# One list of 48 units over four batches for a shared-and-routed expert stage

## The diff under test

The four batches of 12 units become one list of 48 units, on all engines. PE runs the hidden products two units ahead of the down product. The router of batch b+1 stands after unit 9 of batch b on PE, its sigmoid after unit 11 on ACT and its gates after unit 11 on DVE; the gates have two buffers. The four shared down products of a batch accumulate in one PSUM bank and are added to x by one DVE instruction of 512 columns in place of four times four of 128. The preparation steps stand after the down product in place of before it. The down products are fp32 before and after.

```diff
-            hidden(0)
-            for u in range(U):
-                if u + 1 < U:
-                    hidden(u + 1)
-                if U * b + u in STEPS2:
-                    pe_prep_step(pe, 2, STEPS2[U * b + u])
-                down(u)
-                if u == (5 if f == 2 else 4) and nx:
-                    pe.wait_ge(s["sp"], b + 1)
-                    pe_norm(pe, nx)
...
         def pe_f1(pe):
-            def pe_batch(b, m, nx):
-                pe_router(pe, 1, b)
-                pe_units(pe, 1, b, U1, 2, wdown1, whid1, nx)
-            batches(pe, 3, pe_batch)
+            s = F[1]
+
+            def hidden(g):
+                b, u = divmod(g, UN1)
+                if u == 0:
+                    pe.wait_ge(N["xl"], turn_of(3, b) + 1)
+                if g >= 2:
+                    pe.wait_ge(s["aa"], g - 1)
+                for i in range(2):
+                    wh, wl = whid1(u, i, fh), whid1(u, i, fl)
+                    o = bank((2 * g + i) % 4)
+                    nc.tensor.matmul(o, wh, xh[:, b, :], start=True, stop=False)
+                    nc.tensor.matmul(o, wh, xl[:, b, :], start=False, stop=False)
+                    nc.tensor.matmul(o, wl, xh[:, b, :], start=False, stop=True).then_inc(s["h"], 1)
+
+            def down(g):
+                u = g % UN1
+                pe.wait_ge(s["aa"], g + 1)
+                if u in (0, *range(4, UN1)) and slot(g) >= 2:
+                    pe.wait_ge(s["yo"], slot(g) - 1)
+                for q in range(QT):
+                    last = nc.tensor.matmul(bank(5 + slot(g) % 2, 128, off=128 * q), prod1[g % 2][:, 128 * q:128 * q + 128], wdown1(u),
+                                            start=u == 0 and q == 0 or u >= 4, stop=u >= 3, skip_group_check=u < 4)
+                last.then_inc(s["xo"], 1)
+
+            pe_router(pe, 1, 0)
+            hidden(0)
+            hidden(1)
+            for g in range(G1):
+                b, u = divmod(g, UN1)
+                if g + 2 < G1:
+                    hidden(g + 2)
+                down(g)
+                if g in STEPS2:
+                    pe_prep_step(pe, 2, STEPS2[g])
+                if u == 6 and norm_in1(b):
+                    pe.wait_ge(s["sp"], b + 1)
+                    pe_norm(pe, norm_in1(b))
+                if u == 9 and b < B - 1:
+                    pe_router(pe, 1, b + 1)
...
+            scores(0)
+            for g in range(G1):
+                b, u = divmod(g, UN1)
+                act.wait_ge(s["h"], 2 * g + 1)
+                if g >= 2:
+                    act.wait_ge(s["aa"], g - 1)
+                nc.scalar.activation(hb[g % 2], bank((2 * g) % 4), ACT.Silu).then_inc(s["gt"], 1)
+                if u == 8 and norm_in1(b):
+                    act_norm(act, norm_in1(b))
+                if u == 11 and b < B - 1:
+                    scores(b + 1)
+                if g - 2 in STEPS2:
+                    act_prep_step(act, 2, STEPS2[g - 2])
...
+            def product(g):
+                dve.wait_ge(s["gt"], g + 1)
+                dve.wait_ge(s["h"], 2 * g + 2)
+                if g >= 2:
+                    dve.wait_ge(s["xo"], g - 1)
+                nc.vector.tensor_tensor(prod1[g % 2], hb[g % 2], bank((2 * g + 1) % 4), ALU.mult).then_inc(s["aa"], 1)
...
+                if u == 3:
+                    xb = x[:, b, :, :].rearrange("p q d -> p (q d)")
+                    last = nc.vector.tensor_tensor(xb, o, xb, ALU.add)
...
+            choose(0)
+            for g in range(G1):
+                b, u = divmod(g, UN1)
+                product(g)
+                if g >= 2:
+                    add(g - 2)
...
+                if u == 11 and b < B - 1:
+                    choose(b + 1)
+            for g in range(G1 - 2, G1):
+                add(g)
```

More of the change, by code:

```diff
@@ L1625, in build @@
         r0 = sems("r0_", "rt sel rte ch lp")
-        r0d = sems("r0d_", "sb hs kh kl o")
+        r0d = sems("r0d_", "sb hs o")
+        hid = sems("hid_", "hi lo")
         CHAIN0 = 12
@@ L1664, in down @@
             def down(b):
-                pe.wait_ge(r0d["kl"], b + 1)
+                pe.wait_ge(hid["lo"], b + 1)
                 if b >= 2:
@@ L1699, in act_f0 @@
                 act.wait_ge(r0d["hs"], 2 * b + 2)
-                nc.scalar.activation(kept_h[b], hs0[b % 2], ACT.Copy).then_inc(r0d["kh"], 1)
+                nc.scalar.activation(kept_h[b], hs0[b % 2], ACT.Copy).then_inc(hid["hi"], 1)
             act_norm(act, norm_of(2, 0))
@@ L1784, in hidden_kept @@
                     if b >= 2 and g == 0:
-                        dve.wait_ge(r0d["kl"], b - 1)
+                        dve.wait_ge(hid["lo"], b - 1)
                     nc.vector.tensor_tensor(hs0[b % 2][:, g, :], G0[:, b, g, :], bank(2 * (b % 2) + g), ALU.mult).then_inc(r0d["hs"], 1)
             def hidden_low(b):
-                dve.wait_ge(r0d["kh"], b + 1)
-                nc.vector.tensor_tensor(kept_l[b], hs0[b % 2], kept_h[b], ALU.subtract).then_inc(r0d["kl"], 1)
+                dve.wait_ge(hid["hi"], b + 1)
+                nc.vector.tensor_tensor(kept_l[b], hs0[b % 2], kept_h[b], ALU.subtract).then_inc(hid["lo"], 1)
             def residual(b):
@@ L1859, in dve_gated_add @@
[L1859 to L1871, removed]
@@ L1878, in whid1, with slot, norm_in1 @@
             return fw(1, off, 128, part)
+        UN1 = len(U1)
+        G1 = B * UN1
+        prod1 = [hb[8], hb[9]]
+        def slot(g):
+            b, u = divmod(g, UN1)
+            return 9 * b + max(u - 3, 0)
+        def norm_in1(b):
+            return (norms(3, b) or [None])[0]
         def wdown1(u):
@@ L1890, in act_f1, with scores @@
         def act_f1(act):
             s = F[1]
-            U = len(U1)
-            def act_batch(b, m, nx):
+            def scores(b):
+                if b:
+                    act.wait_ge(s["c"], CHAIN1 * b)
                 act.wait_ge(s["lg"], b + 1)
                 nc.scalar.activation(sc_[:, :, 0:8], bank(7, 32).rearrange("p (q e) -> p q e", e=8), ACT.Sigmoid).then_inc(s["sp"], 1)
[L1896 to L1904, removed]
@@ L1905, in act_f1 @@
-            batches(act, 3, act_batch)
+            scores(0)
[11 more added lines that the diff above has]
+                    act_prep_step(act, 2, STEPS2[g - 2])
@@ L1907, in pool_f1 @@
+            for g in (G1 - 2, G1 - 1):
+                if g in STEPS2:
+                    act_prep_step(act, 2, STEPS2[g])
         def pool_f1(pool):
-            U = len(U1)
             pool_prep(pool, 2)
[L1910 to L1917, removed]
@@ L1918, in pool_f1 @@
-            batches(pool, 3, pool_batch)
+            for g in range(G1):
+                b, u = divmod(g, UN1)
+                if u == 3 and norm_in1(b):
+                    pool_rstd(pool, norm_in1(b))
+                if u == 9 and norm_in1(b):
+                    pool_low(pool, norm_in1(b))
+                if g - 2 in STEPS2:
+                    pool_prep_step2(pool, STEPS2[g - 2])
+            for g in (G1 - 2, G1 - 1):
+                if g in STEPS2:
+                    pool_prep_step2(pool, STEPS2[g])
@@ L1920, in dve_f1, with gates1, choose @@
+        CHAIN1 = 7
         def dve_f1(dve):
             s = F[1]
[L1922 to L1925, removed]
+            def gates1(b):
+                return gates[:, :, 8 * (b % 2):8 * (b % 2) + 8]
+            def choose(b):
+                link, n = chainer(dve, s["c"], b, CHAIN1)
                 dve.wait_ge(s["sp"], b + 1)
@@ L1928, in dve_batch @@
                 dve_rank(dve, link, 1, sb_[:, :, 0:8], T1, T2)
[L1929 to L1951, removed]
+                link(nc.vector.tensor_tensor(gates1(b), sc_[:, :, 0:8], rank[:, :, 0:8], ALU.mult))
+                assert n[0] == CHAIN1, n[0]
+            def product(g):
[4 more added lines that the diff above has]
+                nc.vector.tensor_tensor(prod1[g % 2], hb[g % 2], bank((2 * g + 1) % 4), ALU.mult).then_inc(s["aa"], 1)
@@ new lines, in add @@
+            def add(g):
+                b, u = divmod(g, UN1)
+                if u < 3:
+                    return
+                dve.wait_ge(s["xo"], g + 1)
+                if u > 3:
+                    dve.wait_ge(s["yo"], slot(g))
+                o = bank(5 + slot(g) % 2)
+                if u == 3:
+                    xb = x[:, b, :, :].rearrange("p q d -> p (q d)")
+                    last = nc.vector.tensor_tensor(xb, o, xb, ALU.add)
+                else:
+                    for q in range(QT):
+                        xq = x[:, b, q, :]
+                        last = nc.vector.scalar_tensor_tensor(xq, o[:, 128 * q:128 * q + 128], gates1(b)[:, q, U1[u][1]:U1[u][1] + 1],
+                                                              xq, ALU.mult, ALU.add)
+                last.then_inc(s["yo"], 1)
+                if u == UN1 - 1:
+                    dve.wait_ge(s["yo"], slot(g) + 1)
+                    nc.vector.memset(rsm[:, :, 3:4], 0.0).then_inc(done, 1)
@@ new lines, in dve_f1 @@
+            choose(0)
```

(13 more changed lines are left out.)

## The program it belongs to

```python
    xf = x.reshape(-1, d)                      # 2048 rows of 128 (layer-normed)
    shared = jax.nn.silu(xf @ shared_w1.T) * (xf @ shared_w2.T) @ shared_w3.T   # hidden 512
    scores = jax.nn.sigmoid(xf @ router_w.T)   # 8 experts
    _, top_idx = jax.lax.top_k(scores + expert_bias, TOP_K)    # TOP_K = 2
    mask = jax.nn.one_hot(top_idx, N_EXPERTS, dtype=xf.dtype).sum(axis=-2)
    gates = scores * mask
    h12 = jnp.einsum('td,ehd->teh', xf, w12)
    h1, h2 = jnp.split(h12, 2, axis=-1)
    h = jax.nn.silu(h1) * h2 * gates[:, :, None]
    routed = jnp.einsum('teh,edh->td', h, w3)  # each expert: hidden 128
    return (shared + routed).reshape(b, s, d)
```

## Baseline

| | |
|---|---|
| median of 3 runs | 1372.34 us (1368.47 to 1372.52) |
| profiled execution, its own time | 1371.43 us |
| span of the profiled execution | 1369.6 us |
| PE busy | 1133.0 us (83%) |
| DVE busy | 871.9 us (64%) |
| ACT busy | 717.6 us (52%) |
| POOL busy | 641.0 us (47%) |
| fp32 down matmuls (L1845) | 51.0 us, 384 instructions |
| their share of the chain that ended last | 3% |

### Profiler output for the unedited kernel

How to read it: one execution, slowest core, us unless ns; L and a number is a source line. 1 busy time by engine, 2 the same in 40 slices (tenths; PEclk the granted TensorE clock), 3 DMA queues, 4 the chain that set the end, 5 groups by cost and what they waited for, 6 DMA issues and landing times.

```text
span 1369.6 us, 25794 instructions
## 1 busy us (share of the span) xinstructions
PE 1133.0 (83%) x9924; PEld 711.4 (52%) x9924; DVE 871.9 (64%) x2253; ACT 717.6 (52%) x1442; POOL 641.0 (47%) x644
## 2 busy tenths in 40 slices
PE   4578989989997998987999867768888878888766
PEld 2235555655654544544666634435554446656666
DVE  3667666777447964554678744458778854564497
ACT  2256656667774313344445344546776745555355
POOL 2145665656774723444222234524454644454266
PEclk9599999999997969999899978979999979999888
DMA  5000000000003000000000000010000000000000
GB/s 177 1 1 28 15 14 15 15 20 22 28 2 76 2 0 1 1 1 1 14 1 1 1 1 1 1 31 1 1 1 1 1 1 1 1 1 2 1 9 25
DMA packets 9350, 17.76 MB, mean 13 GB/s; under 512 B 5005, under 2 KB 5731, under 8 KB 8893
## 3 DMA queue, kind: packets, MB, share of 16 engines
q1 hardware_dynamic: 9228, 16.12, 4.1%
HBM read 14.52 MB, written 1.05 MB: 11 GB/s over the span
## 4 chain that ended last, share of the span: by engine, by line
PE 56%; DVE 26%; POOL 8%; ACT 4%; issue 4%; SPq 1%; DMA 0%; POOLq 0%; DVEq 0%; ACTq 0%
POOL P L1025 4%; DVE xn L266 3%; PE ps L989 3%; DVE mx L747 3%; PE ps L1845 3%; PE ps L2002 3%; PE ps L1991 2%; PE ps L1992 2%; DVE mx L1183 2%; PE ps L1993 2%; DVE work L1765 2%; PE ps L1174 2%; PE ps L1245 2%; POOL rstd L282 2%; PE ps L1248 2%
## 5 line engine op out<-in xcount | busy, mean ns | idle before, releaser
L1025 POOL TENSOR_TENSOR P<-P 128x512 bf16<-128x512 f32 (+1 forms) x304 | 352.8, 1176 | 313.7 <-ACT P L1010 312.6
L1007 ACT ACTIVATE P<-ps 128x512 bf16<-128x512 f32 (+1 forms) x272 | 162.0, 596 | 99.4 <-PE ps L1248 31.3
L1010 ACT ACTIVATE P<-ps 128x512 f32<-128x512 f32 (+1 forms) x272 | 161.7, 594 | 31.3 <-POOL P L1025 31.3
L1183 DVE TENSOR_REDUCE mx<-ps 128x1 f32<-128x589 f32 x128 | 96.9, 767 | 78.4 <-PE ps L1177 76.8
L747 DVE TENSOR_REDUCE mx<-ps 128x6 f32<-128x462 f32 x144 | 80.0, 580 | 76.4 <-PE ps L733 41.1
L266 DVE TENSOR_SCALAR xn<-x,mv,rstd 128x128 f32<-128x128 f32 x128 | 69.9, 607 | 24.9 <-POOL rstd L282 24.7
L2201 POOL TENSOR_SCALAR work<-work 128x512 f32<-128x512 f32 x36 | 35.0, 972 | 96.1 <-DVE work L2159 96.1
L2239 PE MATMUL ps<-fh,xh 128*128 128x128 bf16 x256 | 50.2, 235 | 15.8 <-DVE x L2368 12.8
L1174 PE MATMUL ps<-work,xh 128*128 128x512 bf16 x128 | 51.9, 409 | 11.5 <-DVE mx L1183 10.6
L2082 ACT ACTIVATE work<-ps,cols 128x512 f32<-128x512 f32 x72 | 47.4, 688 | 21.1 <-PE ps L1993 20.6
L844 PE MATMUL ps<-V,P 128*128 128x27 bf16 (+2 forms) x320 | 32.6, 175 | 30.4 <-POOL P L1025 30.2
(11 more groups left out here) (438 smaller groups left out, 3828.5 us busy)
## 6 DMA issues: line engine op xcount, KB each, us to landing
work<-in_fw SPq DMA_DIRECT2D x12, 439.0 KB, 3.4
pw<-in_pw SPq DMA_DIRECT2D x1, 3008.0 KB, 11.3
attn<-in_selB SPq DMA_DIRECT2D x4, 308.0 KB, 3.7
x<-in_x SPq DMA_DIRECT2D x1, 1024.0 KB, 5.5
attn<-in_g SPq DMA_DIRECT2D x1, 1024.0 KB
out_x<-x SPq DMA_DIRECT2D x4, 256.0 KB, 2.1
attn<-in_g SPq DMA_DIRECT2D x1, 512.0 KB
V<-in_selA SPq DMA_DIRECT2D x1, 308.0 KB, 3.0
```

What stands on the lines that cost most here:

```text
L1007: nc.scalar.activation(Ph[n % 3][0:rows, :], src, ACT.Exp, **kw)
L1010: nc.scalar.activation(Pf[n % 2][0:rows, :], src, ACT.Exp, **kw).then_inc(s["ex"], 1)
L1025: nc.gpsimd.tensor_tensor(Pl[n % 3][0:rows, :], Pf[n % 2][0:rows, :], Ph[n % 3][0:rows, :], ALU.subtract).then_inc(s["pl"], 1)
L1183: nc.vector.tensor_reduce(mx[:, q, h:h + 1], ps[:, p:p + 512 + KC], AX, ALU.max).then_inc(L[0]["mx"], 1)
```

## Timing with the edit

The kernel needs nearly the same time, 0.46% less.

The changed kernel took 1364.63 us (median of 8 runs, 1362.32 to 1366.41), the kernel before 1371.41 us (8 runs). The ratio is 0.9954, 95% interval 0.9942 to 0.9966: by this ratio 6.3 us less, with 4.7 to 8.0 by the interval.

A forecast was written before the change was run, and what follows sets the result against it. The prediction took PE (TensorE) to bound the stage. Three boundaries of 1.97 us, 5.9 in all, less 1.2 that stays, save 4.7 us, giving 1367.6 us, range 1364.5 to 1371.5.

The forecast's parts named there:

- TensorE bounds the stage, and the adds that VectorE is spared buy nothing.: Inside a batch: PE busy 29.30 of 31.00 us without a gap, so saved DVE adds buy nothing there.
- A boundary costs 1.97 us: At three batch boundaries: 1.97 us each, 5.9 in all; some 0.4 stays at each, so 4.7 saved.
- Running two ahead costs nothing at the start and nothing at the end.: Stage start: first product done by 658.2, before the second unit's hidden products end; stage end: same adds trail; no cost.
- The next attention shifts with the end of the stage and keeps its length.: Behind the stage: the next attention starts from the stage's end and should shift with it.
- The rival: At each boundary: gates hold up products, PE waits 3.4 us, not 1.7; adds 5.1, gives 1377.4; chance of slower 0.06.

The follow-up runs named there:

- the later series: The unaltered changed kernel measured again against the kernel before: 1366.52 us (12 runs) against 1368.91 us (23 runs), ratio 0.9984.
- the second trace: The unaltered changed kernel profiled again, against the kernel before: stage 127.12 us, next attention 122.0, ratio 0.9984.

## Looking back

### Why the prediction was right, and where it was not

**The main cause.** The stage is bound by TensorE, and the change takes away most of TensorE's wait at the batch boundaries: 1.70 us at each of the three before, 0.27 at each after, and the whole stage falls from 132.03 to 127.08 us. Two parts are needed for it. With the batches closed on TensorE and all else of the change kept, the stage took 141.4 us, part of it by a fall of the clock. With the boundary open but hidden products only one unit ahead (and the preparation steps back ahead of the down product), it took 132.1 us, or 130.7 with each add nearer to its product. The reason is how much work TensorE has in hand between the router and the first matmul that waits for a product behind the new batch's gates. Two ahead, this is two units' hidden products, two down products and a preparation step, 690.51 - 685.7 = 4.8 us, against 5.1 us of sigmoid, gates and product (685.7 to 690.78). One ahead, an add of 1.1 us also stands in the chain that TensorE waits for, which then outlasts TensorE's work by 1.3 to 1.7 us; 0.4 to 0.55 of that goes with a gates step that took longer beside POOL.

**TensorE bounds the stage, and the adds that VectorE is spared buy nothing.** Right for the stage, and shown: with the four shared products of a batch added apart again, VectorE was busy 10 us longer in the stage, which took 127.11 us, the same.

**A boundary costs 1.97 us (1.70 of wait and 0.27 for a slower first down product), of which about 0.4 stays: 4.7 us saved in all.** Right in mechanism and in size. What stays is 0.27 of wait and 0.17 for a slower first matmul (0.39 in place of 0.22 in the chain), 0.44, so the three boundaries give 3 x 1.53 = 4.6 us. The stage is 4.95 us shorter; the other 0.35 lies in the first batch and at the end and is no part of the predicted sum. Some of it goes with the place of the preparation steps: in the first batch the down product right behind such a step took 1.09 us in place of 0.89, and after the change the hidden matmul right behind it takes 0.32 in place of 0.22, so each of the first three steps costs 0.1 us less.

**Running two ahead costs nothing at the start and nothing at the end.** Neither cost shows in the length. TensorE does wait 0.38 us before the last down product, for the add two units back, as it did not before. From the last boundary's first product to the end of the stage the kernel took 30.66 us (749.57 to 780.23) where it took 30.39 before (755.66 to 786.05). But the preparation step of that batch's first unit, 0.39 us of TensorE, ran ahead of this stretch before and runs in it now, which is more than the difference.

**The next attention shifts with the end of the stage and keeps its length.** This step failed. It became 1.97 us shorter, so the two traces differ by 6.9 us in these two stages and not by 4.7. What differs is the granted clock. The windows view over its first 30 us (stretch and length; busy us and instructions of PE, PEld, DVE, ACT and POOL; granted clock, DMA share, GB/s), before:

```profile
786.05:792.05 6.00, 4.15 (x9) 0.92 (x9) 5.49 (x12) 0.00 (x0) 0.00 (x0) 0.63 0.00 0
792.05:801.05 9.00, 6.38 (x18) 2.37 (x19) 2.06 (x8) 4.06 (x7) 1.16 (x1) 0.50 0.01 2
801.05:816.05 15.00, 10.34 (x95) 5.22 (x94) 6.67 (x21) 6.92 (x13) 7.08 (x8) 0.88 0.00 0
```

and after:

```profile
780.23:786.23 6.00, 3.86 (x10) 0.99 (x10) 5.57 (x12) 0.00 (x0) 0.00 (x0) 0.75 0.00 1
786.23:795.23 9.00, 6.45 (x29) 2.59 (x30) 1.90 (x7) 4.83 (x8) 1.15 (x1) 0.59 0.01 2
795.23:810.23 15.00, 9.93 (x101) 4.94 (x97) 7.14 (x21) 6.34 (x13) 8.23 (x9) 0.89 0.00 0
```

The clock column (third from the end) shows TensorE at 2.4 GHz longer in the first six microseconds (0.75 against 0.63) and back at it before the next nine are over (0.59 against 0.50 throughout), in an attention of the same instructions. With two levels, 0.63 over six microseconds puts the fall to 1.2 GHz 1.6 us behind the end of the stage, and 0.75 puts it 3.0 us behind. The traces go together by this place: the kernel with the open boundary, hidden products one ahead and late adds has 0.63 again and 123.94 us of next attention, as the kernel before; the changed kernel profiled again and the one with the adds apart have 0.76, and 122.01 and 122.00 us; the one with hidden products one ahead and early adds has 0.73 and 121.78. The time at which the stage ends moves the place: nine extra matmuls in the changed kernel, with the same end of the stage, made the stage 1.9 us longer, the clock of the first six microseconds 0.88 and the next attention 1.5 us longer. By the Trainium skill, page "TensorE: Matmul & The Clock Gate", section "What's actually happening", the activity window that sets the clock runs by its own time, so the moment of the rise depends on where in it the work falls. The trace with the nine extra matmuls agrees, with 123.51 us in place of 122.0 behind the same last matmuls.

**The total.** The predicted 1367.6 us lies 3.0 above the measured 1364.63: 0.9 of it because the kernel before itself took 1371.41 us and not the 1372.34 that the sum began from; the other 2.0 is the size of the shorter attention. In the later series the two kernels differed by 2.4 us, half of what the stage gained. So the agreement of the total is in part luck; the stage, shorter by 4.95 us and in the second trace by 4.9, is what bears the mechanism out.

The rival was that the gates, put into VectorE's stream, hold up the products, so that TensorE waits 3.4 us at each boundary. It did not come about with the change (0.27 us). A wait of that kind came with the batches closed on TensorE and hidden products two ahead: 2.44 us at each boundary, with a fall of the clock behind it.

What the place of the preparation steps behind the down product is worth by itself at the boundaries was not tried; the kernels one ahead put it back together with the depth.

### What to carry to other kernels

Opening a boundary helps only as far as the bounding engine has work in hand for the whole chain behind it: add up the chain (here sigmoid, gates, product) and the work ahead, and count every add or bank turn that stands in line. An engine that isn't the bound may give nothing for the work it is spared, as VectorE here for 10 us of adds. A gain in one stage can grow in the next, here by 2.0 us, or shrink again, here by 1.5, where TensorE's clock falls and rises; compare stages and the clock column, not totals alone.

### What the runs showed of the hardware

A step of the gates slows down beside POOL. A DVE step with two SBUF inputs took 0.42 us alone in the changed kernel, and 0.85 or 0.97 us in the two kernels with hidden products one ahead, at each of their boundaries, where a POOL subtraction of 0.91 or 0.77 us ran at the same time. By the Trainium skill, page "SBUF — State Buffer", section "Who interferes with whom", a VectorE instruction with two SBUF inputs contends with a GpSimd one that reads SBUF. The traces agree, with 0.42 against 0.85 us.

With the batches closed on TensorE, the clock fell to 1.2 GHz around the end of each wait of 2.44 us, with a wait of 0.72 six microseconds earlier (matmuls of 0.63 us in place of 0.38). At the waits of 1.70 us of the kernel before it did not: the granted clock of its second batch, which holds such a wait, is 1.00.
